# Four scatter-adds in flight, thresholds loaded a tile ahead and a padding-free highest node in a graph kernel's edge stages

## The chip, the cores and the metric

The kernel runs on one core of a Trainium2 chip. The metric is the device time of one execution in microseconds (us). A core has five engines with instruction streams of their own: TensorE (PE), VectorE (DVE), ScalarE (ACT), GpSimd (POOL) and SyncE (SP). They meet through semaphores. DMAs are issued from SP, ACT and POOL; those with a list of row numbers (gathers and scatters) come from POOL alone.

## What is computed

The input is 100,000 nodes with 128 float32 features, and 50,000 edges with a source, a destination and one of 8 types. Two residual layers run one after the other: a relational convolution (itself two convolutions deep), then graph attention. The change touches the convolution:

```python
def _rgcn_conv(x, W, root, bias, src, dst, etype):
    xW = jnp.einsum('ni,rio->rno', x, W)
    msgs = xW[etype, src]
    seg = etype * N + dst
    agg = jax.ops.segment_sum(msgs, seg, num_segments=R * N)
    cnt = jax.ops.segment_sum(jnp.ones_like(seg, dtype=x.dtype), seg, num_segments=R * N)
    agg = (agg / jnp.maximum(cnt, 1.0)[:, None]).reshape(R, N, -1).sum(axis=0)
    return agg + x @ root + bias

h = jnp.maximum(_layernorm(x), 0.0)
h = jnp.maximum(_rgcn_conv(h, weights[0], ...), 0.0)
x = x + _rgcn_conv(h, weights[1], ...)
```

## The kernel before

It runs in phases, with a barrier between them:

1. Keys `type * 2^17 + destination` are made and sorted on VectorE (to about 270 us of the profiled execution).
2. `dense_first`: for 98 blocks of 1024 nodes, layer norm and the product with `root`, written to `y_scratch`. Beside it POOL gathers the source rows that the edge stage will want, and VectorE interleaves `dst_order`: the work on the sorted list (counts, destination rows, gates), cut into pieces at its `yield`s, one piece for each of nine early blocks.
3. Edge stage of layer 0 (`rgcn_edges`): messages are scatter-added into `y_scratch`.
4. `dense_second` and the edge stage of layer 1, which scatter-adds into `out`. It uses the same lists and the same gates.
5. The attention layer: scores, a softmax over edges, and its own edge stage.

The sorted edges are cut into 398 tiles of 128 (`TILES`), padded so that each type begins a new tile; the padding has the highest node number there is, 131071. Four tiles are a group; there are 100 groups. In a group TensorE merges rows of equal type and destination and multiplies by the type's weight; ScalarE copies the result to `msg`, a ring of four groups; POOL then issues one scatter-add of 128 rows for each tile (L1253). Within a tile no destination comes twice that is not merged; two tiles that hold one destination must not be in flight at once, since both read, add and write the row.

That is what SP takes care of. For each tile `t` it (a) waits until tile `t-3` has landed (`FLIGHT` is 3, one semaphore `put[t % 3]` for each place), (b) loads two thresholds from `gate_a` in SBUF into registers (`value_load`, L1240), (c) waits for tiles `t-1` and `t-2` by these thresholds (L1243), and (d) increments `cleared` (L1244), for which POOL waits ahead of each scatter (L1252). A threshold is 16 where nothing need be waited for, and the count that the tile reaches when it has landed where the two share destinations. `dst_order` writes the thresholds: a gate is shut for tile `t` against `t-d` if `t` is of a later type and its highest node is not below the first of `t-d`, and, for `d = 1` alone, if a group starts with the key on which the last one ended.

SP's loop body for a tile, before:

```python
if t >= FLIGHT:
    sp.wait_ge(put[t % FLIGHT], landed_by(t - FLIGHT + 1, t % FLIGHT))
least = [sp.value_load(gate_a[0:1, n, t:t + 1], min_val=16, max_val=16 * (TILES + 1)) for n in range(min(t, FLIGHT - 1))]
for n in range(len(least)):
    sp.wait_ge(put[(t - 1 - n) % FLIGHT], least[n])
    sp.sem_inc(passed_gate, 1)
sp.sem_inc(cleared, 1)
```

Other users of the landings: ScalarE may overwrite a group of `msg` once all tiles of the group four before have landed, and the last three groups' source rows are gathered at the start of the stage, three of these gathers on the `put` semaphores.

Of the kernel before, what the change touches and what calls it, by code (L numbers as in the profile page):

```python
# [11 lines left out]
N = 100000  # L12
# [5 lines left out]
P = 128  # L18
# [6 lines left out]
NODE_PAD = (1 << KSHIFT) - 1  # L25
LOGN = 16
FREE = (1 << LOGN) // P
LOADP, LOADF = 125, 400
U = 4
GRP = U * P  # L30
TILES = (E + R * (P - 1)) // P
GA = -(-TILES // U)
TA = GA * U
# [13 lines left out]
LIST_ASKS, FIRST_ASK = 8, 3  # L47
BLOCK_PIECES = 6
BACK = 4
FLIGHT = 3  # L50
CT = -(-TA // FLIGHT) * FLIGHT


def gnn_program(nc, x, src, dst, etype, w_rel, roots, biases, w_gat, att, b_gat, out):
# [12 lines left out]
    with ctx:  # L67
# [30 lines left out]
        put_i = sb("put_i", [P, TA], i32)  # L98
        rel_a, gate_a = sb("rel_a", [1, TA], i32), sb("gate_a", [1, FLIGHT - 1, TA], i32)

# [530 lines left out]
@contextmanager  # L631
def dst_order(nc, sem, chain_of, ps, ident, dump, K, count_i, wg, att_bc, key_a, w_a, put_i, rel_a, gate_a):


    f32, i32 = mybir.dt.float32, mybir.dt.int32
    ALU, AX = mybir.AluOpType, mybir.AxisListType
    v = nc.vector
    bank_k, bank_v = ps[2], ps[3]
    banks = (bank_k, bank_v, bank_k)
    with ExitStack() as st:  # L640
        def tb(name, shape, dt=f32):
            return st.enter_context(nc.sbuf_tensor("n_" + name, shape, dt))
        edge_cols, shift_l, shift_r = tb("edge_cols", [P, 2]), tb("shift_l", [2, P]), tb("shift_r", [2, P])
        near = tb("near", [P, 4])
        up_a, down_a = tb("up_a", [P, FREE]), tb("down_a", [P, FREE])
        one_a, tot_a = tb("one_a", [P, 1, FREE]), tb("tot_a", [P, 1, FREE])
        seg_tmp, seg_small, seg_rows = tb("seg_tmp", [P, 1, FREE]), tb("seg_small", [P, 8]), tb("seg_rows", [4, 2, P])
        lead_a = tb("lead_a", [P, TA])
        keyi, node = tb("keyi", [P, TA], i32), tb("node", [P, TA])
        t1, t2 = tb("t1", [P, TA]), tb("t2", [P, TA])  # L650
        put_a = tb("put_a", [P, TA])
        hi_i, hi, meet = tb("hi_i", [1, TA], i32), tb("hi", [1, TA]), tb("meet", [1, TA])
        wa_tmp = tb("wa_tmp", [P, H, 2, F])
        relf, reli = tb("relf", [1, GA, U]), tb("reli", [1, TA], i32)
        same, over = tb("same", [1, GA, U]), tb("over", [1, GA, 1])
        count = tb("count", [1, 1, CT])
        asked, turned, step = sem("a_asked"), sem("a_turned"), sem("a_step")

        def vector(dve):
            link = chain_of(dve, step)  # L660
            yield from neighbours_vector(nc, dve, link, asked, turned, 0, banks, K[0], up_a, down_a,
                                         edge_cols, shift_l, shift_r, near)

            link(v.memset(one_a[:, :, :], 1.0))
            yield from totals_vector(nc, dve, link, asked, turned, 2, banks, one_a[:, :, :], tot_a[:, :, :],
                                     up_a[:, :], down_a[:, :], seg_tmp, seg_small, seg_rows, 1, P, False)

            v.memset(down_a[:, FREE - 1:FREE], 0.0)
            v.reciprocal(tot_a[:, 0, :], tot_a[:, 0, :]).then_inc(asked, 1)
            yield  # L670
            dve.wait_ge(turned, 7)
            take_list(nc, bank_k, w_a, TA)
            link(take_list(nc, bank_v, lead_a, TA))
            link(v.tensor_copy(keyi[:, :], key_a[:, :]))
            link(v.tensor_scalar(keyi[:, :], keyi[:, :], NODE_PAD, None, ALU.bitwise_and))
            link(v.tensor_copy(node[:, :], keyi[:, :]))
            put_rows(nc, link, node, lead_a, dump, t1, t2, put_a, TA, w_a)
            v.tensor_copy(put_i[:, :], put_a[:, :]).then_inc(asked, 1)
            yield
            dve.wait_ge(turned, 8)  # L680
            v.tensor_copy(over[:, :, 0], bank_k[0:1, 0:GA])
            link(v.tensor_copy(hi_i[:, :].rearrange("o (g u) -> o u g", u=U),
                               bank_v[0:1, :].rearrange("o (u g) -> o u g", u=U)[:, :, 0:GA]))
            rel = relf[:, :, :].rearrange("o g u -> o (g u)")
            gate = same[:, :, :].rearrange("o g u -> o (g u)")
            v.tensor_copy(count[:, :, :], count_i[:, :, :])
            v.tensor_copy(reli[:, :], key_a[0:1, :])
            link(v.tensor_scalar(hi_i[:, :], hi_i[:, :], NODE_PAD, None, ALU.bitwise_and))
            v.tensor_copy(hi[:, :], hi_i[:, :])
            link(v.tensor_scalar(reli[:, :], reli[:, :], KSHIFT, None, ALU.logical_shift_right))  # L690
            link(v.tensor_copy(rel, reli[:, :]))
            link(v.tensor_scalar(rel, rel, float(R - 1), None, ALU.min))
            v.tensor_copy(rel_a[:, :], rel)
            for n in range(FLIGHT - 1):

                d = n + 1
                v.memset(gate[:, 0:d], 0.0)
                v.tensor_tensor(meet[:, d:TA], hi[:, d:TA], node[0:1, 0:TA - d], ALU.is_ge)
                link(v.tensor_tensor(gate[:, d:TA], rel[:, d:TA], rel[:, 0:TA - d], ALU.is_gt))
                link(v.tensor_tensor(gate[:, d:TA], gate[:, d:TA], meet[:, d:TA], ALU.mult))  # L700
                if n == 0:
                    link(v.tensor_tensor(same[:, :, 0:1], same[:, :, 0:1], over[:, :, :], ALU.max))
                link(v.tensor_scalar(gate[:, d:TA], gate[:, d:TA], 16.0, None, ALU.mult))
                v.memset(gate_a[:, n, 0:d], 16.0)
                link(v.tensor_tensor(gate_a[:, n, d:TA], gate[:, d:TA], count[:, 0, 0:TA - d], ALU.add))
            wv = wg[:, 0:D].rearrange("p (h f) -> p h f", h=H)
            for side, col in ((1, 0), (0, 1)):
                link(v.tensor_tensor(wa_tmp[:, :, side, :], wv, att_bc[:, :, side * F:(side + 1) * F], ALU.mult))
                link(v.tensor_reduce(wg[:, D + col * H:D + (col + 1) * H], wa_tmp[:, :, side, :], AX.X, ALU.add))
            yield  # L710

        def tensor(pe):
            yield from neighbours_tensor(nc, pe, asked, turned, 0, banks, ident, edge_cols, shift_l, shift_r)
            yield
            yield from totals_tensor(nc, pe, asked, turned, 2, banks, ident, seg_small, seg_rows, 1, P)
            pe.wait_ge(asked, 7)
            turn_list(nc, bank_k, tot_a[:, 0, :], ident)
            turn_list(nc, bank_v, down_a, ident).then_inc(turned, 1)
            yield
            pe.wait_ge(asked, 8)  # L720
            nc.tensor.transpose(bank_k[:, 0:P], up_a[:, 0:P], ident[:, :])
            for c in range(U):
                last = nc.tensor.transpose(bank_v[0:1, c * P:(c + 1) * P], K[0][:, (c + 1) * P - 1:(c + 1) * P], ident[:, :])
            last.then_inc(turned, 1)
            yield

        yield vector(nc.vector), tensor(nc.tensor)


# [121 lines left out]
def after(eng, s, value):  # L851

    if not isinstance(value, int) or value > 0:
        eng.wait_ge(s, value)
# [330 lines left out]
def rgcn_edges(nc, sem, ps, ident, rows, target, W, layer, bias_bc, epsc, key_a, w_a, gat_i, put_i, rel_a,  # L1185
# [6 lines left out]
    ALU, ACT = mybir.AluOpType, mybir.ActivationFunctionType  # L1192
    v = nc.vector
# [3 lines left out]
    with ExitStack() as st:  # L1197
# [20 lines left out]
        def landed_by(tiles, m):  # L1218

            return 16 + 16 * len(range(m, tiles, FLIGHT))  # L1220

# [10 lines left out]
        with nc.Block() as block:  # L1232
            @block.sync
            def _(sp):
                for m in range(FLIGHT):
                    sp.wait_ge(put[m], landed_by(0, m))
                for t in range(TILES):
                    if t >= FLIGHT:
                        sp.wait_ge(put[t % FLIGHT], landed_by(t - FLIGHT + 1, t % FLIGHT))
                    least = [sp.value_load(gate_a[0:1, n, t:t + 1], min_val=16, max_val=16 * (TILES + 1)) for n in range(min(t, FLIGHT - 1))]  # L1240
                    for n in range(len(least)):
                        sp.wait_ge(put[(t - 1 - n) % FLIGHT], least[n])
                        sp.sem_inc(passed_gate, 1)  # L1243
                    sp.sem_inc(cleared, 1)  # L1244

            @block.gpsimd
            def _(pool):
# [21 lines left out]
            def _(dve):  # L1269
                for b in range(GA):  # L1270
                    j, s = b // RING, b % RING
                    of, landed = source(b)
                    if landed is not None:
                        dve.wait_ge(*landed)
                    if b == late[0]:
                        for m in range(FLIGHT):
                            dve.wait_ge(put[m], landed_by(0, m))
# [9 lines left out]
                    for u in range(U):  # L1287
                        t = b * U + u
# [423 lines left out]
```

## Time and profile before

| | us |
|---|---|
| median of 3 runs | 4706.53 |
| lowest and highest | 4684.19, 4722.95 |
| the profiled execution, device time | 4693.09 |
| its span in the trace | 4691.3 |
| POOL busy in the span | 3161.0 |
| PE busy | 3082.2 |
| edge stage of layer 0, first to last scatter issue | 816.6 to 1607.9 |
| edge stage of layer 1, first to last scatter issue | 2245.0 to 3045.0 |

Busy time is a share of the engine's own time; idle time before an instruction is put down to what ended it. "issue" as a releaser means that nothing which the profile shows was waited for. Instructions that only wait, count semaphores, load registers or issue DMAs are SP's whole work here and are not counted as busy; they are found under their lines, with the time each took and the start of the first and last.

### The profile page before, as it was taken

The page shows a single profiled execution, that of the slowest core. Times are in us where ns is not written, and L with a number is a line of the kernel's source. Part 1 is how long each engine was busy: PE and PEld are TensorE (multiplying, and loading weights), DVE is VectorE, ACT ScalarE, POOL GpSimd, SP SyncE. Part 2 cuts the span into 40 slices and gives each one's busy share as a digit, 9 for nine tenths or more (in the row PEclk, how much of TensorE's full clock was granted, in tenths as well). Part 3 has the DMA queues.
Part 4 walks back from the last instruction along what each step waited for, and adds up shares of the span by engine and source line. Part 5 has one row for each costly group of instructions (what it writes and reads, how often), then busy time and mean ns, then how long its engine had stood idle before and what let it go on. Part 6 is the DMA issues. An engine that isn't in the chain of part 4 may idle for free. (4 is left out here: it accounts for less than half of the span.)

```text
span 4691.3 us, 66134 instructions
## 1 busy us (share of the span) xinstructions
PE 3082.2 (66%) x15675; PEld 2467.7 (53%) x15675; DVE 2642.8 (56%) x8845; ACT 1636.9 (35%) x3704; POOL 3161.0 (67%) x2785
## 2 busy tenths in 40 slices
PE   0137666666565499999766556457776777548886
PEld 0136565444444266666544334256666666447775
DVE  9987776544444288883433333134444444588886
ACT  3349887433333122221222111145545555300000
POOL 0056776777777776663787777777777777337776
PEclk9989998888888688888888888755555555579998
DMA  1038997344444499998434444323333333224443
GB/s 37 0 120 272 311 313 249 35 47 68 65 68 62 84 301 312 352 353 291 45 34 55 63 67 64 38 84 103 104 105 101 106 106 102 66 87 154 154 154 110
DMA packets 345407, 614.87 MB, mean 131 GB/s; under 512 B 63039, under 2 KB 168118, under 8 KB 344886
## 3 DMA queue, kind: packets, MB, share of 16 engines
q0 software_dynamic: 177856, 181.84, 22.2%
q1 hardware_dynamic: 135030, 345.64, 21.5%
q10 hardware_dynamic: 32256, 84.42, 5.3%
q8 instruction: 96, 1.57, 0.1%
q14 instruction: 169, 1.38, 0.1%
HBM read 344.53 MB, written 267.12 MB: 130 GB/s over the span
## 5 line engine op out<-in xcount | busy, mean ns | idle before, releaser
L1348 PE MATMUL ps<-e_Sw,e_hid 128*128 128x512 f32 (+3 forms) x1600 | 650.1, 564 | 534.3 <-ACT e_hid L1315 265.1
L1399 POOL DMA_INDIRECT s_xin<-out,s_gidx x784 | 750.3, 957 | 247.9 <-issue 225.5
L1348 PEld LDWEIGHTS ps<-e_Sw,e_hid 128*128 128x128 f32 x1600 | 370.4, 243 | 816.4 <-ACT e_hid L1315 289.1
L1253 POOL DMA_INDIRECT out<-e_msg,put_i x398 | 626.1, 1573 | 175.7 <-issue 160.0
L1253 POOL DMA_INDIRECT y_scratch<-e_msg,put_i x398 | 618.4, 1554 | 174.8 <-issue 150.7
L1289 DVE TENSOR_SCALAR e_Sw<-ps,key_a,w_a 128x512 f32<-128x512 f32 (+3 forms) x800 | 433.0, 603 | 483.4 <-PE ps L1340 483.4
L1606 POOL DMA_INDIRECT out<-g_msg,g_pidx x392 | 384.8, 982 | 250.4 <-DVE g_msg L1646 134.6
L1328 ACT ACTIVATE e_msg<-ps 128x512 f32<-128x512 f32 x200 | 119.4, 597 | 1051.1 <-DMA out<-e_msg,put_i 606.5
L1431 DVE TENSOR_TENSOR s_hid<-s_xin,bias_bc 128x1024 f32<-128x1024 f32 x98 | 120.8, 1233 | 511.8 <-DMA s_xin<-out,s_gidx 511.8
L1475 PE MATMUL ps<-ident,s_hid 128*128 128x128 f32 x784 | 192.7, 427 | 277.2 <-ACT s_hid L912 277.2
L1483 PE MATMUL ps<-wg,s_hidT 128*128 128x128 f32 x784 | 305.4, 493 | 67.3 <-ACT s_hidT L1456 67.3
L912 ACT ACTIVATE s_hid<-s_hid,s_nbias,s_rstd 128x128 f32<-128x128 f32 x784 | 312.0, 480 | 46.2 <-DVE s_nbias L897 46.2
L930 POOL DMA_INDIRECT early<-in_x,gat_i x120 | 115.6, 963 | 308.7 <-issue 308.7
L930 POOL DMA_INDIRECT d_grow<-y_scratch,gat_i x236 | 236.2, 1001 | 127.7 <-issue 68.5
L930 POOL DMA_INDIRECT d_grow<-in_x,gat_i x268 | 252.9, 944 | 99.1 <-issue 82.0
L1674 PE MATMUL ps<-g_gs,g_S 128*128 128x128 f32 x1960 | 270.4, 299 | 75.0 <-DVE g_msg L1646 72.1
L912 ACT ACTIVATE d_hid<-d_xin,d_nbias,d_rstd 128x128 f32<-128x128 f32 x784 | 310.9, 480 | 0.0
L1475 PEld LDWEIGHTS ps<-ident,s_hid 128*128 128x128 f32 x784 | 153.7, 223 | 285.7 <-ACT s_hid L912 177.2
L1143 ACT ACTIVATE d_hidT<-ps,b_col 128x512 f32<-128x512 f32 x196 | 128.8, 685 | 499.2 <-PE ps L1165 490.7
L1674 PEld LDWEIGHTS ps<-g_gs,g_S 128*128 128x128 f32 x1960 | 252.3, 210 | 90.0 <-issue 84.3
L1069 PE MATMUL ps<-root,d_hidT 128*128 128x128 f32 x1568 | 228.4, 306 | 106.1 <-DVE d_yo L1026 106.0
L1175 PEld LDWEIGHTS ps<-root,d_hidT 128*128 128x128 f32 x1568 | 211.5, 209 | 154.7 <-issue 154.7
(296 smaller groups left out, 6753.6 us busy)
## 6 DMA issues: line engine op xcount, KB each, us to landing
d_xin<-in_x SPq DMA_DIRECT2D x98, 512.0 KB
y_scratch<-d_yo SPq DMA_DIRECT2D x98, 512.0 KB
d_xin<-y_scratch SPq DMA_DIRECT2D x98, 512.0 KB, 8.1
d_rin<-in_x SPq DMA_DIRECT2D x98, 512.0 KB, 6.3
out<-d_yo ACTq DMA_DIRECT2D x98, 512.0 KB, 7.4
spool_scratch<-d_grow SPq DMA_DIRECT2D x126, 256.0 KB, 7.2
e_back<-spool_scratch ACTq DMA_DIRECT2D x126, 256.0 KB, 2.7
o_scratch<-s_xin SPq DMA_DIRECT2D x98, 256.0 KB, 2.0
```

What stands on the lines that cost most here:

```text
L912: last = nc.scalar.activation(hid[s][:, r, :], x[s][:, r, :], mybir.ActivationFunctionType.Relu, bias=nbias[s][:, r:r + 1], scale=rstd[s][ ...
L930: nc.gpsimd.indirect_dma_start(to[:, u, :], None, table, bass.IndirectOffsetOnAxis(ap=gat_i[:, t:t + 1], axis=0)).then_inc(done, 16)
L1069: mm = nc.tensor.matmul(bank[:, r * D:(r + 1) * D], hidT[s % 2][:, k * 4 + r, :], root, start=True, stop=True)
L1175: mm = nc.tensor.matmul(bank[:, r * D:(r + 1) * D], hidT[s % 2][:, k * 4 + r, :], root, start=False, stop=r == 3)
L1253: nc.gpsimd.indirect_dma_start(target, bass.IndirectOffsetOnAxis(ap=put_i[:, t:t + 1], axis=0), msg[b % RING][:, t % U, :], None, compute_ ...
L1289: eq = v.tensor_scalar(Sw[s % 2][:, u, u * P:GRP], ps[s % 2][:, u * P:GRP], key_a[:, t:t + 1], w_a[:, t:t + 1], ALU.is_equal, ALU.mult)
L1348: mm = nc.tensor.matmul(ps[2 + s % 2][:, u * P:GRP], hid[s % 2][:, u, :], Sw[s % 2][:, u, u * P:GRP], start=u == 0, stop=u == U - 1)
L1399: nc.gpsimd.indirect_dma_start(xin[s][:, side * U + u, :], None, rows, bass.IndirectOffsetOnAxis(ap=gidx[s][:, side, u:u + 1], axis=0)).th ...
L1475: t = nc.tensor.transpose(ps[2 * (s % 2) + k][:, u * P:(u + 1) * P], hid[s][:, k * U + u, :], ident[:, :])
L1483: nc.tensor.matmul(ps[4 + s % 2][:, u * D:(u + 1) * D], hidT[s % 2][:, u, :], wg[:, 0:D], start=True, stop=True)
L1606: nc.gpsimd.indirect_dma_start(target, bass.IndirectOffsetOnAxis(ap=pidx[s][:, u:u + 1], axis=0), msg[s][:, u, :], None).then_inc(put[s], 16)
L1674: mm = nc.tensor.matmul(ps[2 + s % 2][:, to * D:(to + 1) * D], S[s % 2][:, u, to * P:(to + 1) * P], gs[s % 2][:, u, :], start=to == 0, sto ...
```

## The change

Three edits. `FLIGHT` becomes 4: SP waits for the landing of tile `t-4`, and there are three thresholds for a tile instead of two (`gate_a` gets a third row). SP loads the thresholds of tile `t+1` at the head of tile `t`'s body, ahead of its waits. And the highest node of a tile is no longer read from its last key but is the highest node number under 100,000 in it, for which VectorE makes a reduction over the whole list; the transposes on TensorE read that instead.

```diff
-FLIGHT = 3
+FLIGHT = 4
...
-            v.tensor_copy(put_i[:, :], put_a[:, :]).then_inc(asked, 1)
+            v.tensor_copy(put_i[:, :], put_a[:, :])
+            link(v.tensor_copy(node_i[:, :], K[0][:, :]))
+            link(v.tensor_scalar(node_i[:, :], node_i[:, :], NODE_PAD, None, ALU.bitwise_and))
+            link(v.tensor_copy(tot_a[:, 0, :], node_i[:, :]))
+            link(v.tensor_scalar(real[:, :], tot_a[:, 0, :], float(N), None, ALU.is_lt))
+            link(v.tensor_tensor(real[:, :], real[:, :], tot_a[:, 0, :], ALU.mult))
+            v.tensor_reduce(top[:, :], real[:, :].rearrange("p (c e) -> p c e", c=U), AX.X, ALU.max).then_inc(asked, 1)
...
-            v.tensor_copy(reli[:, :], key_a[0:1, :])
-            link(v.tensor_scalar(hi_i[:, :], hi_i[:, :], NODE_PAD, None, ALU.bitwise_and))
-            v.tensor_copy(hi[:, :], hi_i[:, :])
+            link(v.tensor_copy(reli[:, :], key_a[0:1, :]))
...
-                last = nc.tensor.transpose(bank_v[0:1, c * P:(c + 1) * P], K[0][:, (c + 1) * P - 1:(c + 1) * P], ident[:, :])
+                last = nc.tensor.transpose(bank_v[0:1, c * P:(c + 1) * P], top[:, c:c + 1], ident[:, :])
...
+                def least_before(t):
+                    return [sp.value_load(gate_a[0:1, n, t:t + 1], min_val=16, max_val=16 * (TILES + 1)) for n in range(min(t, FLIGHT - 1))]
+
+                least = least_before(0)
                 for t in range(TILES):
+                    least_next = least_before(t + 1) if t + 1 < TILES else []
                     if t >= FLIGHT:
                         sp.wait_ge(put[t % FLIGHT], landed_by(t - FLIGHT + 1, t % FLIGHT))
-                    least = [sp.value_load(gate_a[0:1, n, t:t + 1], min_val=16, max_val=16 * (TILES + 1)) for n in range(min(t, FLIGHT - 1))]
                     for n in range(len(least)):
                         sp.wait_ge(put[(t - 1 - n) % FLIGHT], least[n])
                         sp.sem_inc(passed_gate, 1)
                     sp.sem_inc(cleared, 1)
+                    least = least_next
...
-                        dve.wait_ge(*landed)
+                        after(dve, *landed)
```

Where the change moves instructions. On SP, early in layer 0's edge stage, three tiles before (a `value_load` is a TENSOR_LOAD and two register instructions, shown as ISA; instructions that only wait or count are not rows, and their waits stand at the next row):

```order
L1240 TENSOR_LOAD gate_a [waits e0_put0,e0_put2]
L1240 ISA x2
L1240 TENSOR_LOAD gate_a
L1240 ISA x2
L1240 TENSOR_LOAD gate_a [waits e0_put1,e0_put0]
L1240 ISA x2
L1240 TENSOR_LOAD gate_a
L1240 ISA x2
L1240 TENSOR_LOAD gate_a [waits e0_put2,e0_put1]
```

And two tiles of the same place now:

```order
L1243 TENSOR_LOAD gate_a [waits e0_put0,e0_put3,e0_put2,e0_put1]
L1243 ISA x2
L1243 TENSOR_LOAD gate_a
L1243 ISA x2
L1243 TENSOR_LOAD gate_a
L1243 ISA x2
L1243 TENSOR_LOAD gate_a [waits e0_put1,e0_put0,e0_put3,e0_put2]
L1243 ISA x2
L1243 TENSOR_LOAD gate_a
L1243 ISA x2
```

A tile had two loads with their register instructions and has three, so 9 instructions of SP for a tile (6 for the loads, 2 gates, 1 count) have become 13 (9, 3 and 1), and all of a tile's waits now stand together ahead of the next tile's loads.

On VectorE, in `dst_order` beside `dense_first`, what stood behind the cast of the destination rows before (the rows of `d_` names are the dense block's):

```order
L678 CAST put_i<-n_put_a 128x400
L875 BN_STATS d_stats<-d_xin 128x6 x8
L891 RECIPROCAL d_rstd<-d_rstd 128x8
L884 BN_AGGR d_mv<-d_stats 128x2 x8
L897 SCALAR_TENSOR_TENSOR d_nbias<-d_mv,d_rstd 128x8
```

And now:

```order
L679 CAST put_i<-n_put_a 128x400
L680 CAST n_node_i<-K_a 128x512
L681 TENSOR_SCALAR n_node_i<-n_node_i 128x512
L682 CAST n_tot_a<-n_node_i 128x512
L683 TENSOR_SCALAR n_real<-n_tot_a 128x512
L684 TENSOR_TENSOR n_real<-n_real,n_tot_a 128x512
L685 TENSOR_REDUCE n_top<-n_real 128x4
L880 BN_STATS d_stats<-d_xin 128x6 x8
```

Six instructions over 128x512 stand ahead of the next block's statistics. In the piece after it the two on `hi_i` are gone and the third row of gates has come behind the second:

```order
L702 MEMSET n_same 1x3
L703 TENSOR_TENSOR n_meet<-n_hi,n_node 1x397
L704 TENSOR_TENSOR n_same<-n_relf 1x397
L705 TENSOR_TENSOR n_same<-n_same,n_meet 1x397
L708 TENSOR_SCALAR n_same<-n_same 1x397
L709 MEMSET gate_a 1x3
L710 TENSOR_TENSOR gate_a<-n_same,n_count 1x397
```

These seven are all that is new in that piece; the rest of it is as before.

## Rows read from the trace of the kernel before

**Rows 1.** Stretches: engines' busy us (instructions), granted clock, DMA share, GB/s.
```profile
core 0: us, PE busy (x) PEld busy (x) DVE busy (x) ACT busy (x) POOL busy (x), PEclk, DMA share, GB/s
275.00:352.00 77.00, 38.24 (x230) 34.42 (x230) 69.69 (x304) 43.43 (x113) 58.74 (x60) 0.83 0.53 171
352.00:792.00 440.00, 301.53 (x2144) 271.95 (x2144) 320.49 (x1733) 380.58 (x967) 307.64 (x326) 0.92 0.89 297
816.00:1611.00 795.00, 465.12 (x1957) 322.16 (x1955) 346.72 (x1349) 283.77 (x681) 618.66 (x399) 0.85 0.45 55
2245.00:3048.00 803.00, 476.53 (x1942) 327.22 (x1940) 264.70 (x479) 156.39 (x292) 626.15 (x398) 0.83 0.43 52
```

**Rows 2.** L1253, all scatters: ns min/median/max, first and last start; times to landing.
```profile
L1253 POOL DMA_INDIRECT y_scratch<-e_msg,put_i x398: 1552/1553/1626, 816.6 to 1607.9; - x199
L1253 POOL DMA_INDIRECT out<-e_msg,put_i x398: 1552/1565/2079, 2245.0 to 3045.0; - x199
  ACT e_msg L1328: 1.5, 1
DMA to landing us min/median/max: 3.2/3.3/5.6
```

**Rows 3.** POOL in order of time, 1029 to 1040: start, us, what, idle before.
```profile
1029.37 1.55 POOL L1253 DMA_INDIRECT y_scratch<-e_msg,put_i  x1 [0.31 <-issue]
1031.23 1.55 POOL L1253 DMA_INDIRECT y_scratch<-e_msg,put_i  x1 [0.30 <-issue]
1033.09 1.55 POOL L1253 DMA_INDIRECT y_scratch<-e_msg,put_i  x1 [0.30 <-issue]
1037.56 1.55 POOL L1253 DMA_INDIRECT y_scratch<-e_msg,put_i  x1 [2.92 <-SPq L1244]
```

**Rows 4.** POOL in order of time around tile 52, a shut gate.
```profile
915.03 1.55 POOL L1253 DMA_INDIRECT y_scratch<-e_msg,put_i  x1 [0.30 <-issue]
919.24 1.55 POOL L1253 DMA_INDIRECT y_scratch<-e_msg,put_i  x1 [2.66 <-issue]
```

**Rows 5.** SP's lines, 1035.40 to 1038.2: ns min/median/max, first and last start.
```profile
L1240 SPq TENSOR_LOAD <-gate_a x4: 263/263/263, 1035.5 to 1037.4; - x4
L1240 SPq FUSED_REGOPS  x4: 147/147/147, 1035.8 to 1037.7; - x4
L1240 SPq SEQ_ASSERT  x4: 18/18/18, 1036.0 to 1037.9; - x4
L1244 SPq EVENT_SEMAPHORE  x3: 17/17/17, 1035.4 to 1038.1; - x3
L1243 SPq EVENT_SEMAPHORE  x4: 17/17/17, 1036.6 to 1038.0; - x4
```

**Rows 6.** The same lines, 1101.35 to 1104.35, and L1240 over all.
```profile
L1240 SPq TENSOR_LOAD <-gate_a x4: 261/262/315, 1101.5 to 1103.6; - x4
L1244 SPq EVENT_SEMAPHORE  x3: 17/17/17, 1101.4 to 1104.3; - x3
L1240 SPq TENSOR_LOAD <-gate_a x1586: 260/269/535, 807.4 to 3043.0; - x199
```

**Rows 7.** SP's waits in the edge stage of layer 0, then 1: us, times, longest.
```profile
SPq L1240 <- DMA y_scratch<-e_msg,put_i: 237.6, 330, 11.4
SPq L1243 <- DMA y_scratch<-e_msg,put_i: 21.8, 10, 3.8
SPq L1240 <- DMA out<-e_msg,put_i: 252.3, 333, 11.5
SPq L1243 <- DMA out<-e_msg,put_i: 18.7, 10, 3.2
```

**Rows 8.** DVE in order of time: pieces of `dst_order`.
```profile
296.49 0.69 DVE L328 TENSOR_REDUCE n_seg_small<-n_up_a 128x1 f32<-128x512 f32 x1
306.88 0.43 DVE L315 TENSOR_SCALAR n_seg_tmp<-n_down_a 128x512 f32<-128x512 f32 x1
307.34 0.69 DVE L316 TENSOR_TENSOR n_one_a<-n_tot_a,n_seg_tmp 128x512 f32<-128x512 f32 x1
328.96 0.57 DVE L676 CAST n_node<-n_keyi 128x400 f32<-128x400 int32 x1
338.88 0.35 DVE L688 TENSOR_SCALAR n_hi_i<-n_hi_i 1x400 int32<-1x400 int32 x1
339.26 0.36 DVE L689 CAST n_hi<-n_hi_i 1x400 f32<-1x400 int32 x1
344.36 0.56 DVE L698 TENSOR_TENSOR n_meet<-n_hi,n_node 1x398 f32<-1x398 f32 x1
347.23 0.29 DVE L708 TENSOR_TENSOR n_wa_tmp<-wg,att_bc 128x128 f32<-128x128 f32 x1
```

More of the change, by code:

```diff
@@ L651, in dst_order @@
         put_a = tb("put_a", [P, TA])
-        hi_i, hi, meet = tb("hi_i", [1, TA], i32), tb("hi", [1, TA]), tb("meet", [1, TA])
+        hi, meet = tb("hi", [1, TA]), tb("meet", [1, TA])
+        node_i, real, top = tb("node_i", [P, FREE], i32), tb("real", [P, FREE]), tb("top", [P, U])
         wa_tmp = tb("wa_tmp", [P, H, 2, F])
@@ L681, in vector @@
             v.tensor_copy(over[:, :, 0], bank_k[0:1, 0:GA])
-            link(v.tensor_copy(hi_i[:, :].rearrange("o (g u) -> o u g", u=U),
-                               bank_v[0:1, :].rearrange("o (u g) -> o u g", u=U)[:, :, 0:GA]))
+            v.tensor_copy(hi[:, :].rearrange("o (g u) -> o u g", u=U),
+                          bank_v[0:1, :].rearrange("o (u g) -> o u g", u=U)[:, :, 0:GA])
             rel = relf[:, :, :].rearrange("o g u -> o (g u)")
```

## Prediction

> **What bounds the kernel now.** I read the stretches first. In both edge stages the DMA engines are under half busy and PE, DVE and ACT have room, while POOL is busy for 78% of the time [rows 1]. Its scatters take 1.553 us at the median and come in a row with 0.30 us between them: 1.86 us from start to start (1029.37, 1031.23, 1033.09) [rows 2, 3]. That is the floor, since POOL makes the descriptors of one scatter after the other: 397 steps of 1.857 are 737.2 us. The stages last 791.3 and 800.0 us from first to last issue [rows 2], so 54.1 and 62.8 us, 117 in all, are waits of POOL for `cleared`. Only one wait for a message is seen, of 1.5 us [rows 2]: PE, ACT and DVE are not what POOL waits for, and `msg` runs ahead.
>
> The 117 us are of two kinds. One is shut gates. I worked them out from the seeded inputs: sorted and padded, the types take 51, 49, 49, 49, 49, 50, 50 and 48 tiles, and eight of the 99 group boundaries fall between equal keys (tiles 52, 120, 168, 180, 200, 300, 348 and 396). At such a tile the step is 4.21 us (915.03 to 919.24) [rows 4], 2.35 more than the floor; eight make 18.8 us a stage. The other kind, 35.3 and 44.0 us, is landings: SP waits for tile t-3, then does its loads. From a landing to `cleared` the loads and gates take about 1.3 us [rows 5], and POOL starts 0.8 us after `cleared` (counted at 1036.8 by the trace, start at 1037.56) [rows 3]. Three steps are 5.57 us, so a landing may take about 3.45 us. The median is 3.3 and the longest 5.6 [rows 2].
>
> **The price of SP's body.** With nothing to wait for, SP now needs for a tile: between three counts 1035.4 and 1038.1, two tiles in 2.7 us, 1.34 each (1.335 by the parts below); in a slower piece 1101.4 to 1104.3, 1.45 each [rows 5, 6]. A second look agrees: of 791.3 and 800.0 us SP waits 259.4 and 271.2 [rows 7], and the rest over 397 tiles is 1.34 and 1.33. I take 1.36, near the low end, for there are few slow pieces. That is under 1.857, so SP has been hidden behind POOL.
>
> A load is 0.263 + 0.147 + 0.018 = 0.428 us busy; a gate or a count is 0.017. Two loads, two gates and a count are 0.907, and the remaining 0.43 of 1.335 lies in the nine steps between them, 0.048 each [rows 5]. So a third load (three instructions) adds 0.428 + 0.143 = 0.57, and a third gate 0.065. Loading ahead takes the loads off the way from a landing to `cleared`, but not off SP: they stand in the same stream, once for each tile. The new body is 1.36 + 0.57 + 0.065 = 1.995; I add 0.035 for loads that take longer than the median (up to 0.535) [rows 6] and for a first gate that now holds two waits, and get **2.03 us, over POOL's 1.857**. Low end: the fastest pieces with nothing added, 1.97. High end: 1.45 + 0.60 + 0.065, 2.11.
>
> [...]
>
> **The sum, part by part.** *Four in flight.* A landing may now take over 6 us before it holds anything, and the longest is 5.6 [rows 2]: waits for t-4 vanish. The 35.3 and 44.0 us go, if nothing takes their place. *SP's body* takes it: SP counts once in 2.03 us and POOL follows. A gated tile still waits for the tile just before it and counts after three gates instead of two: 4.21 + 0.07 = 4.28. No slack is left there, so 389 steps of 2.03 and 8 of 4.28 are 789.7 + 34.2 = 823.9. At a stage's start SP counts some 3 us ahead of POOL, which then runs at 1.857 for about 17 tiles: -2.9. **821.0 us a stage: +29.7 against 791.3, +21.0 against 800.0.** PE, ACT and DVE get more room; ACT waits for landings of a group issued 12 tiles ago, and one semaphore more costs it nothing that `msg`'s lead of groups does not hide.
>
> *The highest node.* Padding sits only in a type's last tile, and a gate needs a tile of an earlier type among the last three: 48 tiles and more lie between. The first tiles of a type have low nodes and those before them high ones. So with either reading of the highest node, and also at distance three, no such gate is shut; only the eight boundaries count, and they are kept. The edit saves nothing.
>
> *Its price* is on DVE beside `dense_first`. Six instructions over 128x512: two casts at 0.57 x 512/400 = 0.73, two scalar ones at 0.46, a product at 0.72 and a reduction at 0.69 are 3.8 us; the third row of gates is 347.23 - 344.36 = 2.9; two on `hi_i` go, -0.7 [rows 8]: 6.0 us. From 275 to 352 DVE is 91% busy and DMA only 0.53; afterwards DMA is at 0.89 and cannot make it up [rows 1]. I take +5 of at most 6; a gain has no reason here. If the gathers beside it set that phase's end it is 0. The transposes are as many as before, and the waits for the last groups' gathers are the same landings.
>
> Sum: 29.7 + 21.0 + 5 = +56 us. The profiled execution took 4693.09, 13 under the median; the difference is laid on the median: 4706.5 + 56 = **4762**, 1.2% slower. About 1%, 47 us, is what a measurement of this kernel can tell from no change.
>
> **Rivals.**
> 1. *SP stays hidden.* If the third load overlapped with what is there, POOL would bound again: 389 x 1.857 + 8 x 4.28 = 756.6, so -34.7 - 43.4 + 5 = -73, 4633. It decides at a third load of 0.43 us (1.857 - 1.36 - 0.065). Against it: in [rows 5] four loads stand one behind the other and none is under 0.57 from the next. Chance 0.08. [...] The trace has 0.263 for the load alone, without the two register instructions behind it that `value_load` brings.
> 2. *SP bounds, but at the low end.* At 1.97 a stage is 797.6: +6.3 - 2.4, with +0 to 6 on DVE about +7: 4714, no change that is seen. For it: the fastest pieces [rows 5]. Against: they are the fastest. Up to a body of 2.01 (+41) the result stays within 1%. Chance 0.26 for 1.96 to 2.01.
> 3. *SP is dearer*: more of the slow loads, fetching a program that is 4 instructions a tile longer. At 2.11 a stage is 852: +61 + 52 + 5, 4824. Chance 0.10 for over 2.09.
> 4. *Padding did shut gates*, and the edit opens them. Every shut gate leaves a step of 4.2 us; beyond the eight there are steps like the 4.47 at 1037.56 [rows 3], which is at tile 113, no group's start and no type's first: a late landing. Each gate opened would give 2.3 us. Chance 0.02, with the time of the forecast less 5 to 10.
>
> **How the numbers follow.** The forecast (a body of 2.01 to 2.09) has 0.54. Slower by over 1%: most of it, 0.45, and rival 3, 0.10: 0.55. Within 1%: the rest of it, 0.09, rivals 2 and 4, 0.28: 0.37. Faster: 0.08. The range 4712 to 4815 goes from rival 2's low end almost to rival 3's; outside lie the faster rival (0.08), the dearest of rival 3 and an unlucky median (0.1).
>
> **What would show it.** Right: in the changed kernel SP's lines hardly wait for landings except at eight tiles a stage, SP counts every 2.0 us with three loads 0.57 apart, POOL's usual idle time before a scatter is about 0.47 instead of 0.30 us and now put down to SP's count, and stages last 815 to 830 us. DVE has 6 us more before 360 and the first scatter comes some 5 us later. Wrong: idle times of 0.30 throughout (rival 1), or stages under 800 us; a first scatter at the same 816 us would strike the DVE term alone.

## The result, and the profile after

The changed kernel takes 4734.5 us (median of 9 runs, 4714.0 to 4736.5) beside 4699.7 us for the kernel before (9 runs, 4681.7 to 4723.0). The ratio is 1.0067, with a 95% interval of 1.0044 to 1.0090: slower by 0.7%, or 35 us by the medians, where 56 had been forecast. The time lies in the range, but under the 1% that the forecast named as the line, so the likeliest class ("slower by over 1%") was missed.

The two profiled executions differ by 43.3 us (4734.6 and 4691.3 us of span). POOL's scatter line divides them, all 398 tiles of each layer with the first and last start, as in [rows 2]:

```profile
L1263 POOL DMA_INDIRECT y_scratch<-e_msg,put_i x398: 1552/1552/1627, 820.5 to 1625.5; - x199
L1263 POOL DMA_INDIRECT out<-e_msg,put_i x398: 1552/1565/2119, 2281.4 to 3090.2; - x199
DMA to landing us min/median/max: 3.2/3.3/5.6
```

| stretch, us | before | after | difference |
|---|---|---|---|
| start to first scatter | 816.6 | 820.5 | +3.9 |
| edge stage, layer 0 | 791.3 | 805.0 | +13.7 |
| between the stages | 637.1 | 656.0 | +18.9 |
| edge stage, layer 1 | 800.0 | 808.8 | +8.8 |
| from there to the end | 1646.3 | 1644.4 | -1.9 |

A scatter takes what it took and lands as late as it did. The edge stages grew by 22.5 us together, and the stretch between them, in which nothing was changed, by 18.9. That stretch is TensorE's. In the same view as [rows 1], from layer 0's last scatter to layer 1's first, before and after:

```profile
1608.00:2245.00 637.00, 613.48 (x2931) 418.81 (x2932) 450.82 (x1100) 133.65 (x205) 398.52 (x401) 0.84 0.90 310
1626.00:2281.00 655.00, 631.51 (x2927) 432.37 (x2928) 453.58 (x1100) 133.77 (x204) 398.57 (x401) 0.82 0.89 301
```

TensorE is busy for 96% of it in both, with the same work in it. It was busy 18.0 us longer at a granted clock of 0.82 instead of 0.84, each a mean of parts at 1.00 and parts at 0.50 (after, 2000 to 2002 us and 1750 to 1752 us). Whether that belongs to the change is a question of its own below.

Next are SP's waits in the edge stage of layer 0, then of layer 1 (who waited for what: us, times, longest), which answer [rows 7]:

```profile
SPq L1252 <- DMA y_scratch<-e_msg,put_i: 26.7, 12, 6.1
SPq L1252 <- DMA out<-e_msg,put_i: 28.3, 11, 6.0
```

SP waited 259 and 271 us for landings, in some 340 places a stage; now it waits 27 and 28 us, in a dozen. One of these is of the first tiles of the stage (6.1 and 6.0 us); the rest are the eight shut gates and a few of 0.3 to 0.4 us. Otherwise it works all the time. Its lines over two tiles of layer 0, which answer [rows 5]:

```profile
L1243 SPq TENSOR_LOAD <-gate_a x6: 260/266/268, 1000.6 to 1003.6; - x6
L1243 SPq FUSED_REGOPS  x6: 147/147/147, 1000.9 to 1003.9; - x6
L1243 SPq SEQ_ASSERT  x6: 18/18/18, 1001.1 to 1004.1; - x6
L1252 SPq EVENT_SEMAPHORE  x6: 17/17/28, 1002.2 to 1004.3; - x6
L1253 SPq EVENT_SEMAPHORE  x3: 17/17/17, 1000.5 to 1004.4; - x3
```

Three counts, 1000.5 to 1004.4: two tiles in 3.9 us. POOL in order of time beside it (start, us, what, idle before) answers [rows 3]:

```profile
1003.23 1.55 POOL L1263 DMA_INDIRECT y_scratch<-e_msg,put_i  x1 [0.38 <-issue]
1005.17 1.55 POOL L1263 DMA_INDIRECT y_scratch<-e_msg,put_i  x1 [0.39 <-issue]
1007.11 1.55 POOL L1263 DMA_INDIRECT y_scratch<-e_msg,put_i  x1 [0.39 <-issue]
```

The step is 1.94 instead of 1.86 us: 1.55 busy and 0.39 idle, where 0.30 stood. The median of all steps is 1.944 us in layer 0 and 1.940 in layer 1 (1.858 and 1.870 before). These idle times are still put down to "issue", not to SP: the wait instruction of POOL's sequencer ends over half a microsecond ahead of the scatter it lets through (at 1004.45 for the one at 1005.17, 0.73 us), and the view put none of the three down to it. The name after the arrow would have misled; the size of the idle time did not.

### The profile page after: what moved, and what is told of

It reads as the page before. It is cut to its first block and busy times, and to the rows that moved or that the text cites. A ratio compares the mean times of both kernels' runs of the same rounds, so it can differ in the third digit from the quotient of the medians.

```text
span 4734.6 us, 69307 instructions
## 1 busy us (share of the span) xinstructions
PE 3094.2 (65%) x15675; PEld 2475.6 (52%) x15675; DVE 2651.1 (56%) x8856; ACT 1636.4 (35%) x3704; POOL 3162.4 (67%) x2785
```

## The experiments

The theory: SP's loop body, with a third load in it, has become longer than POOL's step and sets the pace of both edge stages. The rivals: the new order of the body, four in flight as such, the new highest node, or where the tiles lie in memory. All ratios are to the kernel before, run beside each kernel on the same chip.

### e1: three in flight, loaded ahead

```diff
-FLIGHT = 4
+FLIGHT = 3
```

> The changed kernel with FLIGHT back at 3: two loads a tile, still loaded a tile ahead, the new highest node kept. Theory (SP's loop body is the bound of the changed kernel, 1.94 us a tile against 1.86 of POOL): with two loads the body is about 1.35 us and SP is hidden again; loading ahead takes 1.1 us of loads off the way from a landing to the count, so landings up to about 4.5 us hold nothing. Stages of about 397 x 1.857 + 8 x 2.35 + some 8 for fetches and rare late landings = 765 us instead of 805 and 809; ratio to before about 0.99 (0.985 to 0.995). Rival (the slower stage comes from the new order of SP's body or from the new highest node, not from the third load): stages stay near 800, ratio 1.00 to 1.007.

Measured: 0.989 (0.9856 to 0.9924). The scatter line:

```profile
L1263 POOL DMA_INDIRECT y_scratch<-e_msg,put_i x398: 1552/1554/1627, 811.9 to 1571.5; - x199
L1263 POOL DMA_INDIRECT out<-e_msg,put_i x398: 1552/1567/2139, 2215.2 to 2990.6; - x199
```

The stages are 759.6 and 775.4 us, so 45.4 and 33.4 shorter than the change's. The order of the body is not what slows; it is worth 31.7 and 24.6 us against the kernel before. SP's waits in this kernel's layer 0, from 830 to 1580 us, show that SP has time again:

```profile
SPq L1252 <- DMA y_scratch<-e_msg,put_i: 220.7, 297, 4.9
```

### e2: four in flight, loads behind the landing wait

Edit to the changed kernel:

```diff
-                    least_next = least_before(t + 1) if t + 1 < TILES else []
...
+                    least = least_before(t)
                     for n in range(len(least)):
...
-                    least = least_next
```

> The changed kernel with each tile's three loads put back behind its landing wait: FLIGHT 4, not ahead. Theory (SP's throughput is the bound): the body holds the same three loads and three gates, so the count still comes every 1.94 us and stages last 800 to 812 us; ratio 1.003 to 1.010, as the change. Only the gated tiles move: their loads are now done while the tile before is in flight too, so no difference there either. Rival (SP is bound by waiting for landings): stages grow by over 10 us against the changed kernel, since 1.7 us of loads stand behind each landing.

Measured: 1.0071 (1.0046 to 1.0097); stages of 807.4 and 810.4 us, a median step of 1.944 us in both. With SP bound, it is the number of loads that counts and not where they stand. Loading ahead was worth 56 us in e1 and is worth 4 here.

### e3: one load instruction for three registers

```diff
-                    return [sp.value_load(gate_a[0:1, n, t:t + 1], min_val=16, max_val=16 * (TILES + 1)) for n in range(min(t, FLIGHT - 1))]
+                    if t == 0:
+                        return []
+                    return list(nc.values_load_multi_w_load_instructions(gate_a[0:1, 0:min(t, FLIGHT - 1), t], (mybir.EngineType.SP,),
+                                                                         min_val=16, max_val=16 * (TILES + 1))[1])
```

> The changed kernel with one load instruction that fills the three registers of a tile, with the three bounds checks kept: FLIGHT 4, loaded ahead. Theory: the body loses two loads of 0.30 us each start to start and is about 1.35 us, under POOL's 1.86; POOL bounds again, no landing holds it, eight gates of 2.4 us stay: stages of 760 to 766 us, ratio to before 0.985 to 0.993. Rival (waits on four semaphores or four in flight are themselves slower, through POOL or the DMA queue): steps stay over 1.90 us though the body is shorter.

Measured: 0.9882 (0.9835 to 0.9928), stages of 758.4 and 770.3 us with a median step of 1.858 and 1.870. So four in flight costs the edge stages nothing in itself, and the steps are as before where SP's body fits under POOL's. But the body is not the 1.35 us that I expected. SP's line over the whole run:

```profile
L1245 SPq TENSOR_LOAD <-gate_a x794: 279/663/898, 810.9 to 2990.3; - x199
```

A load of three registers takes 0.663 us, one of a single register 0.267. So one instruction saved only 0.14 us of load time and two changes of instruction; SP's counts come every 1.748 us at the median where it waits for nothing, 0.11 under POOL's step. The direction was right and the margin far smaller than thought.

### e4: the highest node alone

The kernel before with the new highest node (the tiles that it needs, and `hi` copied straight from the bank, left out here):

```diff
+            link(v.tensor_copy(node_i[:, :], K[0][:, :]))
+            link(v.tensor_scalar(node_i[:, :], node_i[:, :], NODE_PAD, None, ALU.bitwise_and))
+            link(v.tensor_copy(tot_a[:, 0, :], node_i[:, :]))
+            link(v.tensor_scalar(real[:, :], tot_a[:, 0, :], float(N), None, ALU.is_lt))
+            link(v.tensor_tensor(real[:, :], real[:, :], tot_a[:, 0, :], ALU.mult))
+            v.tensor_reduce(top[:, :], real[:, :].rearrange("p (c e) -> p c e", c=U), AX.X, ALU.max).then_inc(asked, 1)
...
-                last = nc.tensor.transpose(bank_v[0:1, c * P:(c + 1) * P], K[0][:, (c + 1) * P - 1:(c + 1) * P], ident[:, :])
+                last = nc.tensor.transpose(bank_v[0:1, c * P:(c + 1) * P], top[:, c:c + 1], ident[:, :])
```

> The kernel before with the new highest node alone. Theory: eight shut gates a stage as before, both stages within 4 us of 791 and 800; the first scatter comes 3 to 5 us later than at 816.6 for the 3 us more that VectorE works beside the dense blocks; ratio 1.000 to 1.002. Rival (padding did shut gates): a stage gets 2.4 us shorter for each gate opened. Second rival (the list work costs nothing): the first scatter stays at 816.6.

Measured: 1.0004 (0.9981 to 1.0027). Stages 792.5 and 798.7 us: eight steps of 4.4 and 4.2 us at the eight tiles, as before. Padding shut no gate with these edges. The first scatter came at 813.8, not 3 to 5 us later; the first expectation failed there.

### e5 and e6: where the tiles lie in memory

In the first traces the stretch between the edge stages took 634 to 644 us with `FLIGHT` 3 and 652 to 656 with 4. The third row of `gate_a` moves every later tile by 1568 bytes a partition. e5 does this to the kernel before; e6 gives the changed kernel 32 bytes more, which restores each tile's place within 64 bytes:

```diff
         rel_a, gate_a = sb("rel_a", [1, TA], i32), sb("gate_a", [1, FLIGHT - 1, TA], i32)
+        sb("space", [P, 392])
```

(and `[P, 8]` in e6.)

> The kernel before with one unused SBUF tile of 392 floats a partition behind the gates, so that every later tile lies 1568 bytes further on, as in the changed kernel: same program otherwise. In five traces with FLIGHT 3 or 4 the stretch from layer 0's last scatter to layer 1's first took 634 to 644 us with FLIGHT 3 and 652 to 656 with FLIGHT 4, though nothing in it was changed. Theory (the addresses do it): this kernel shows 650 to 656 us there instead of 637, its edge stages stay at 791 and 800, ratio 1.003 to 1.005. Rival (it belongs to four in flight, or to chance from run to run): 634 to 644 us, ratio 1.000.

> The changed kernel with an unused tile of 32 bytes a partition, so that later tiles lie 1600 instead of 1568 bytes beyond their places before, at the same place within 64 bytes. Theory (place within 64 bytes decides the 12 to 19 us between the edge stages): 634 to 644 us there instead of 656, edge stages still 805 and 809, first scatter near 817, ratio 1.001 to 1.004. Rival (not the place within 64 bytes): 650 to 656 us, ratio as the change, 1.0067.

Measured: e5 0.9991 (0.9972 to 1.0010), e6 1.0044 (1.0022 to 1.0065). e5's profile did show the longer stretch, 652.7 us from 1620.4 to 2273.1:

```profile
L1254 POOL DMA_INDIRECT y_scratch<-e_msg,put_i x398: 1552/1553/1626, 822.2 to 1620.4; - x199
L1254 POOL DMA_INDIRECT out<-e_msg,put_i x398: 1552/1565/2124, 2273.1 to 3075.7; - x199
```

By these lines alone the theory of addresses would have stood. But that execution, 4723.5 us, was the slowest of the kernel's ten; the median is 4697.9 beside 4699.3. e6 kept 649.3 us in spite of its place. So neither theory of addresses holds up, and the length of this stretch in a single execution is a poor witness for them.

The traces do show what the length goes with: TensorE's granted clock. These are the stretch in e5 and in e9 (which is told of further down), the longest but one and the shortest of the twelve kernels profiled:

```profile
1620.00:2273.00 653.00, 628.86 (x2931) 431.35 (x2932) 451.79 (x1100) 133.85 (x205) 401.78 (x402) 0.82 0.89 302
1579.00:2206.00 627.00, 603.94 (x2930) 409.61 (x2931) 450.97 (x1100) 132.90 (x205) 397.77 (x401) 0.86 0.91 315
```

TensorE is busy for 96% of it in all twelve, and length times granted clock is 534 to 540 us in each. What lets the clock differ from one execution to the next, no run here shows.

### e7: two more loads

e1 with two loads more in each tile, whose values nothing uses:

```diff
                     least_next = least_before(t + 1) if t + 1 < TILES else []
+                    for n in range(2):
+                        sp.value_load(gate_a[0:1, n, t:t + 1], min_val=16, max_val=16 * (TILES + 1))
```

> e1_three_ahead with two more loads a tile whose values nothing uses: four loads and two gates in SP's body. Theory (SP's body bounds, 0.56 us for each load): the body is 1.335 + 2 x 0.556 = 2.45 us, and so is the step of the scatters; with gates at 4.2 a stage is 389 x 2.45 + 34 = 987 us, the two stages together 440 us longer than in e1, ratio about 1.08. Rival (loads overlap with waits of SP or of POOL): a stage under 900 us.

Measured in two runs: 1.0894 (1.0846 to 1.0941), stages of 1001.2 and 1001.0 us.

```profile
L1265 POOL DMA_INDIRECT y_scratch<-e_msg,put_i x398: 1552/1552/1626, 824.8 to 1826.0; - x199
L1265 POOL DMA_INDIRECT out<-e_msg,put_i x398: 1552/1564/2128, 2471.8 to 3472.8; - x199
  SPq L1255: 507.7, 542
```

The third line is what POOL waited for in all (us, times): now it is SP's count by name. POOL's scatters are the same 1.55 us, and its step is 2.458 us. SP's count comes every 2.446 us; less e1's 1.335, that is 0.556 for each load. Nothing of a load hides in SP's stream.

The stages are 14 us longer than the 987 expected. SP's counts show why: 45 and 46 of its bodies, in layer 0 and layer 1, took 2.77 us instead of 2.45. The gaps in SP's stream that no wait explains lie 128 instructions of SP apart in 46 of 46 cases in layer 0 and in 44 of 45 in layer 1 (15 a tile here, so one tile in 8.5). It is the same in the changed kernel, as told below.

### e8, e9 and e10: the part that pays

e8 is the kernel before with nothing but its two loads moved a tile ahead (`after` on VectorE, the last line of the change's diff, is the same wait with three in flight; with four it leaves out one wait for a count of zero):

```diff
+                def least_before(t):
+                    return [sp.value_load(gate_a[0:1, n, t:t + 1], min_val=16, max_val=16 * (TILES + 1)) for n in range(min(t, FLIGHT - 1))]
+
+                least = least_before(0)
                 for t in range(TILES):
+                    least_next = least_before(t + 1) if t + 1 < TILES else []
...
-                    least = [sp.value_load(gate_a[0:1, n, t:t + 1], min_val=16, max_val=16 * (TILES + 1)) for n in range(min(t, FLIGHT - 1))]
...
                     sp.sem_inc(cleared, 1)
+                    least = least_next
```

> The kernel before with its two loads a tile moved a tile ahead, and nothing else of the change: FLIGHT 3, old highest node, tiles of memory where they were. Theory: as e1, stages of 760 and 772 to 776 us, first scatter at 812 to 817, 634 to 644 between the stages: 58 us less than before, ratio 0.986 to 0.990. If the new highest node cost anything, this is up to 3 us faster than e1, under what can be seen in the median.

Measured: 0.9871 (0.9833 to 0.9909), 4633.4 us, with stages of 759.7 and 772.5.

e9 is e3 with the old highest node and e6's 32 bytes:

```diff
+        sb("space", [P, 8])
...
-                last = nc.tensor.transpose(bank_v[0:1, c * P:(c + 1) * P], top[:, c:c + 1], ident[:, :])
+                last = nc.tensor.transpose(bank_v[0:1, c * P:(c + 1) * P], K[0][:, (c + 1) * P - 1:(c + 1) * P], ident[:, :])
```

e10 is e8 once more, on the same chip beside e9.

> e3_one_load with the old highest node and the tiles of memory at their place within 64 bytes: four in flight, loaded ahead, one load instruction a tile, SP's body 1.745 us as in e3 and so hidden. It stands beside e10, which has three in flight and two loads. Theory (the stretch between the edge stages, 631 to 653 us with FLIGHT 3 and 649 to 656 with 4 so far, differs by chance alone): stages 758 and 770 us, 2 to 4 us shorter in all than e10, median within 5 us of e10's, ratio 0.986 to 0.989. Rival (four in flight costs some 10 us outside the edge stages): 649 to 656 us again between the stages, median 6 to 12 us over e10's, ratio 0.989 to 0.991.

> e8_ahead_alone again, beside e9 on one chip: stages 760 and 773 us, ratio 0.985 to 0.988; between the stages 630 to 646 us by either theory.

Measured: e9 0.9872 (0.9844 to 0.9899), e10 0.9889 (0.9862 to 0.9915). The scatter lines of e9:

```profile
L1262 POOL DMA_INDIRECT y_scratch<-e_msg,put_i x398: 1552/1553/1626, 819.8 to 1578.7; - x199
L1262 POOL DMA_INDIRECT out<-e_msg,put_i x398: 1552/1566/2143, 2206.1 to 2973.5; - x199
```

The stretch between is 627.4 us here, the shortest of all with four in flight, and the median is under e10's (4634.3 and 4644.1). The rival, a cost of four in flight outside the edge stages, finds no support. It isn't struck out for every kernel: the four others with four in flight, all with the new highest node, took 649 to 656 us, at a granted clock of 0.82 to 0.83. With three in flight the stretch took 631 to 653 us at 0.85 to 0.82. So the 18.9 us in the profile of the change are TensorE's clock in that execution, and no run ties the clock to the change; single executions of one kernel (4682 to 4723 us for the kernel before) differ by as much.

e8 and e9 are both faster than the two kernels compared here, by 1.3% than the one before. Their intervals don't tell them apart.

## Why the prediction came out as it did

**The bound (right).** SP's body became longer than POOL's step, and POOL follows the count. The forecast had the floor of 1.857 from POOL making the descriptors of one scatter after the other. What POOL makes in that time no run shows; the runs show it busy for 1.552 us with each scatter and idle for 0.30, and a median step of 1.858 us in layer 0 before, in e3 and in e9. e7 puts loads in and the stages follow one for one; e3 takes load time out and the step falls back to POOL's. Some of the signs named ahead were there: SP hardly waits but at the shut gates, loads stand 0.55 us apart. Others were off: the stages of 805 and 809 us lie under the 815 to 830 named, SP counts every 1.94 us and not every 2.0, POOL's idle time was 0.39 and not 0.47, and "issue" stayed the name it is put down to.

**What four in flight takes away (right in layer 0, in part in layer 1).** The landing waits vanished: of SP's waiting 27 and 28 us are left, 6 of them at the first tiles of a stage and nearly all the rest at the shut gates. In e3 and e9 the steps apart from the eight gates are only 1 us over the floor of 1.857 in layer 0's total, against 34 before. In layer 1 they are 14 and 10 us over it, against 44 before: so 10 to 14 of the 44.0 us that the forecast put down to landings are not. There scatters and steps are a little longer throughout (a median step of 1.870).

**The price of the body (mis-sized).** The forecast put 1.36 + 0.57 + 0.065 + 0.035 = 2.03 us. The body is 1.944 where it runs undisturbed, and the mean step apart from the gates is 1.980 and 1.990 in the two layers. Three terms were too large: the start, 1.36, where undisturbed pairs run at 1.335; the load, 0.57, which is 0.556; and the gate, 0.065, for which 0.053 is left (1.944 - 1.335 - 0.556). The last, 0.035 for disturbances, had the right size: the mean is 0.036 and 0.050 over the median. But some of it had been counted in 1.36 already, and the reasons given for it (long loads, a gate that holds two waits) are not what the trace shows. Of 2,376 loads in the changed kernel 4 took over 0.4 us. What recurs is one body of about 2.27 us in ten: 37 in layer 0 and 42 in layer 1, which make 12 and 14 us over 1.944. Two such counts of SP:

```profile
L1253 SPq EVENT_SEMAPHORE  x2: 17/17/17, 938.8 to 941.1; - x2
```

In the body between them one change of instruction takes 0.35 us (940.63 to 940.98) instead of some 0.05 (0.046 at the median). Each stage has 38 such gaps that no wait explains, of 0.330 to 0.363 us. From one to the next it is exactly 128 instructions of SP, 9.8 bodies of 13, in 34 of 37 cases in layer 0 and in 35 of 37 in layer 1, and 256 in the others. Outside the gates 34 of the slow bodies of layer 0 and 38 of those of layer 1 hold one, and these make 11 and 13 of the 12 and 14 us. From the gap that ends at 980.25 to the one that begins at 999.32, SP's lines are 30 + 29 + 29 + 30 + 10 = 128 instructions:

```profile
L1243 SPq FUSED_REGOPS  x30: 147/147/147, 980.2 to 999.2; - x30
L1243 SPq SEQ_ASSERT  x29: 18/18/18, 980.5 to 998.8; - x29
L1243 SPq TENSOR_LOAD <-gate_a x29: 260/267/280, 980.8 to 998.9; - x29
L1252 SPq EVENT_SEMAPHORE  x30: 17/17/28, 980.5 to 998.2; - x30
L1253 SPq EVENT_SEMAPHORE  x10: 17/17/17, 980.7 to 998.2; - x10
```

A transfer of 8192 bytes starts on the queue that carries instructions (q14) 0.97 to 1.30 us after the start of the gap at 30 of the 38 in layer 0 and at 32 of the 38 in layer 1, and the number of these transfers in a run follows the length of SP's program. Before, in e3, in the change and in e7, with 9, 11, 13 and 15 instructions a tile, SP has 8,924, 10,502, 12,084 and 13,698 instructions in all, which is 12.3, 12.4 and 12.6 times 128 more from one to the next; the transfers are 12, 13 and 12 more:

```profile
q14 instruction: 169, 1.38, 0.1%
q14 instruction: 181, 1.48, 0.1%
q14 instruction: 194, 1.59, 0.1%
q14 instruction: 206, 1.69, 0.1%
```

So rival 3's "fetching a program that is 4 instructions a tile longer" points at something real, at 0.03 us a tile. That the fetch causes the gap is argued from the spacing; no run takes it away.

POOL pauses too, at the same tiles of both layers: eight single steps of 2.3 us and more stand at the same places, and at seven of these SP had counted 1.49 us or more ahead of the start. Tile 60 (at 940.28) is one:

```profile
937.63 1.55 POOL L1263 DMA_INDIRECT y_scratch<-e_msg,put_i  x1 [0.30 <-issue]
940.28 1.55 POOL L1263 DMA_INDIRECT y_scratch<-e_msg,put_i  x1 [1.09 <-issue]
942.13 1.55 POOL L1263 DMA_INDIRECT y_scratch<-e_msg,put_i  x1 [0.30 <-issue]
943.99 1.55 POOL L1263 DMA_INDIRECT y_scratch<-e_msg,put_i  x1 [0.30 <-issue]
945.85 1.55 POOL L1263 DMA_INDIRECT y_scratch<-e_msg,put_i  x1 [0.30 <-issue]
```

SP had counted 1.49 us ahead of that start, where 0.78 is usual, so this is POOL's own pause. But SP goes on counting meanwhile, and POOL then steps by 1.86 until it has caught up: the next starts come 1.08, 0.91, 0.81 and 0.77 us behind their counts. A pause costs the stage something only where a gate or the end comes before that; ahead of the gates this is 1 to 2 us a stage. In e1 the step to tile 60 is 1.86 us (924.47 to 926.33). What POOL does in the pause, no run here tells.

**The sum of a stage.** 821.0 us was forecast and 805.0 and 808.8 measured. With the median body: 389 x 1.944 = 756.2, and eight gates at 4.35 = 34.8 (4.28 forecast). That leaves 14.0 and 17.8 us, of which SP's slow bodies are 12 and 14, and the rest is POOL's unrecovered pauses and small disturbances. The gain at the start was 1 us in layer 0 and not 2.9: after the wait for the first landing SP was only 1.96 us ahead of POOL there, not 3. Against before, +13.7 and +8.8 stand where +29.7 and +21.0 were forecast. That is 28 us less in the stages, more than the 21 by which the whole (+35 by the medians) stayed under the forecast (+56). So the total came out nearer than its main part: some 12 us outside the stages, where 5 had been forecast, made up for a part of the error. As far as the runs show, that is luck.

**The highest node (mechanism right, price not seen).** It opens no gate: e4 keeps the eight long steps. Its six instructions and the third row of gates do stand on VectorE:

```profile
332.97 0.41 DVE L680 CAST n_node_i<-K_a 128x512 int32<-128x512 f32 x1
335.58 0.69 DVE L685 TENSOR_REDUCE n_top<-n_real 128x4 f32<-128x512 f32 x1
352.93 1.65 DVE L880 BATCH_NORM_STATS2 d_stats<-d_xin 128x6 f32<-128x128 f32 x8
```

The six took 3.2 us from 332.97 to 336.19 (3.8 forecast), and the statistics behind the lists begin at 352.93, 4.4 us later than the 348.52 of before, where 6.0 had been forecast. The first scatter, however, came at 811.9 to 824.8 us in the seven profiled kernels that have the new node and at 812.9 to 822.2 in the five that have the old one: the 5 us of the forecast are below what that stretch varies by, and e4's ratio allows -0.2 to +0.3%. Whether the delay reaches the end stays open.

**Rivals.** "SP stays hidden" had its threshold right: the third load had to cost under 0.43 us, and it costs 0.556. Of these the load itself is 0.267; the two register instructions behind it, 0.165 busy, and the changes between them are the larger part. In e3 each further register of one load cost about 0.2 us: 0.663 - 0.267 = 0.396 for two registers more. "SP bounds, but at the low end" gave +4 in the two stages at a body of 1.97; the measured +22.5 lies between it and the forecast's +50.7. By its band, a body of 1.96 to 2.01, it is the rival that came true: the mean body is 1.98 to 1.99, and the result stayed within 1%. It had a chance of 0.26, against 0.54 for the forecast's 2.01 to 2.09.

What the 35 us of the medians hold beyond the 22.5 of the stages, some 12 us, is not told apart from run-to-run scatter: the interval of the ratio alone is 22 us wide, and e6, the same program but for 32 bytes, came to +22 us. A difference in TensorE's granted clock, as in the two profiles, could hold it; the runs without a profile don't show the stretch.

## What to carry to other kernels

When a serial helper engine clears work for another, compare the whole of its loop body with the step of the engine it serves, not only the part that lies between the event and the release: moving loads ahead shortens the second, deepening the window lengthens the first. Here the cheap half (loads a tile ahead, 1.3% faster) and the dear half (a third threshold) were made in one change, and the dear one ate the other. Before building a wider window, count what the narrow one still costs once the latency is off its path: of the 79 us that a pair of stages lost beyond POOL's floor and the gates, e8 recovers 59 with three in flight, and e9 65 with four and a single load.

And before reading a cause out of a stretch that the change doesn't touch, look at its granted clock and at the engine that fills it.

## What the runs showed of the hardware that I had not expected

A load of registers from SBUF took longer with more registers: 0.267 us for one (the change) and 0.663 for three in one instruction (e3), both medians. What `value_load` adds for its bounds check (0.147 and 0.018 busy) brings a single value to 0.556 from start to start (e7 against e1).

SP's stream had gaps of 0.330 to 0.363 us that no wait explains, where 0.046 is the median: 38 in each stage of the change, 128 instructions apart in 69 of 74 cases (256 in the others), and in e7 128 apart in 90 of 91. In the change a transfer of 8192 bytes on q14 started 0.97 to 1.30 us after the start of 62 of the 76 gaps. The bodies that hold a gap, gated tiles left out, cost the change 11 us in layer 0 and 13 us in layer 1.

POOL pauses by 0.7 to 1.4 us at tiles 60, 113, 174, 223, 288, 333 and 345 in both layers of the change and of e6 (steps of 2.65 to 3.29 us), where its waits end late. In layer 0 of e3, where it is cleared early, the same steps take 1.86 to 2.01. It makes the time up again unless a gate comes first.

The stretch between the edge stages, with TensorE busy for 96% of it, took 627 us at a granted clock of 0.86 and 656 at 0.82, with the same work. A single profile can so show a stretch 16 us longer where the median shows nothing: e5 with its 652.7 us, against a ratio of 0.9991.
